# Moving the feed-forward stages one head pair earlier in a fused attention and feed-forward layer

**Trace summary.** One profiled execution on the slowest core, in us unless ns is written; L12 is line 12 of the kernel. 1 busy time (PEld: TensorE's weight loads), 2 busy tenths in 40 slices (PEclk: granted clock), 3 DMA queues, 4 the chain that ended last, 5 costly groups with the idle time before them and its releaser, 6 DMA issues.

```text
span 3452.9 us, 27899 instructions; the slowest of 8 cores (3428.1 to 3452.9 us)
## 1 busy us (share of the span) xinstructions
PE 1861.0 (54%) x7360; PEld 579.8 (17%) x7360; DVE 1454.5 (42%) x2455; ACT 1685.0 (49%) x1721; POOL 162.1 (5%) x256
## 2 busy tenths in 40 slices
PE   0463452067777677681405453423777776867604
PEld 0121220011122122120202220200111211212201
DVE  2244544301534634625424544441116265373463
ACT  0135545467775756651102544553777566566301
POOL 0000011100000000000000010001000000000000
PEclk9975786589889889896757776756888998988857
DMA  5411211262322413302062121017223042141211
GB/s 83 104 49 31 55 37 37 55 124 56 80 52 67 117 28 91 92 14 61 13 134 52 46 61 31 24 32 139 68 68 86 21 117 66 40 126 45 48 26 37
DMA packets 325787, 217.11 MB, mean 63 GB/s; under 512 B 276224, under 2 KB 284544, under 8 KB 325632
## 3 DMA queue, kind: packets, MB, share of 16 engines
q1 hardware_dynamic: 287488, 109.87, 14.2%
q0 software_dynamic: 38144, 105.45, 12.5%
HBM read 169.03 MB, written 42.21 MB: 61 GB/s over the span
## 4 chain that ended last, share of the span: by engine, by line
DVE 27%; ACT 27%; PE 23%; DMA 10%; issue 7%; SPq 4%; DVEq 1%; ACTq 0%; POOL 0%; POOLq 0%
ACT pool L1103 14%; PE psc L646 3%; DVE dump L371 3%; DVE dump L368 3%; PE psc L681 3%; DVE pool L861 3%; DMA pool<-s_vaug 3%; PE psc L945 3%; PE psc L920 3%; DMA pool<-x 2%; PE p_attA L1045 2%; ACT pool L508 2%; ACT pool L537 2%; ACT pool L511 2%; ACT pool L540 2%
## 5 line engine op out<-in xcount | busy, mean ns | idle before, releaser
L1103 ACT ACTIVATE pool<-psc 128x1024 bf16<-128x1024 f32 x1024 | 1049.1, 1024 | 556.7 <-PE psc L1085 477.3
L1045 PE MATMUL p_attA<-pool 128*65 128x512 bf16 x1024 | 427.8, 418 | 399.8 <-ACT pool L1103 245.8
L1078 PE MATMUL psc<-pool 64*128 64x512 bf16 x1024 | 417.6, 418 | 94.7 <-DMA pool<-s_vaug 94.7
L1053 PE MATMUL p_attB<-pool 128*65 128x512 bf16 x1024 | 425.9, 416 | 0.0
L1108 DVE CAST pool<-p_attA 1x512 bf16<-1x512 f32 x64 | 43.8, 685 | 894.8 <-PE p_attB L1053 872.7
L1085 PE MATMUL psc<-pool 64*128 64x512 bf16 x1024 | 417.7, 418 | 0.0
L461 PE MATMUL psc<-dump,ones_bf 128*128 128x512 bf16 x64 | 35.7, 585 | 435.5 <-DVE dump L455 435.5
L895 PE MATMUL psc<-pool,w_sb 128*128 128x512 bf16 x512 | 133.6, 419 | 247.8 <-DVE smc L884 239.9
L681 PE MATMUL psc<-w_sb,pool 128*128 128x512 bf16 x512 | 155.6, 473 | 173.6 <-DVE pool L696 173.1
L1045 PEld LDWEIGHTS p_attA<-pool 128*65 128x65 bf16 x1024 | 114.5, 112 | 723.5 <-issue 723.5
L1078 PEld LDWEIGHTS psc<-pool 64*128 64x128 bf16 x1024 | 91.3, 94 | 552.9 <-issue 552.9
(11 more groups left out here) (128 smaller groups left out, 2409.4 us busy)
## 6 DMA issues: line engine op xcount, KB each, us to landing
pool<-s_vaug SPq DMA_DIRECT2D x64, 520.0 KB, 4.6
pool<-s_kfm SPq DMA_DIRECT2D x64, 512.0 KB, 3.3
pool<-x POOLq DMA_DIRECT2D x8, 2048.0 KB, 9.6
pool<-x POOLq DMA_DIRECT2D x32, 512.0 KB, 3.6
out<-pool POOLq DMA_DIRECT2D x32, 512.0 KB, 2.9
s_vaug<-pool POOLq DMA_DIRECT2D x32, 260.0 KB, 2.3
s_qfm<-pool POOLq DMA_DIRECT2D x32, 256.0 KB, 4.4
s_kfm<-pool POOLq DMA_DIRECT2D x32, 256.0 KB, 4.6
```

Source lines behind the costliest of these rows:

```text
L1045: T(lambda t, c=c, po=po, vof=vof: t.matmul(p_attA[0:65, :], vsl[:, vof:vof + 65], PT[:, po:po + 512], start=(c == 0), stop=(c == 15), ski ...
L1053: tk = T(lambda t, c=c, po=po, vof=vof: t.matmul(p_attB[0:65, :], vsl[:, vof + 65:vof + 130], PT[:, po + 512:po + 1024], start=(c == 0), s ...
L1078: T(lambda t, kof=kof, qof=qof, reg=reg: t.matmul(psc[:, reg:reg + 512], Ksl[0:64, kof:kof + 128], Qsl[0:64, qof:qof + QB], start=True, st ...
L1103: lambda s, reg=reg, po=po: s.activation(PT[:, po:po + 1024], psc[:, reg:reg + 1024], AF.Exp, scale=0.125),
```

**Timings so far.**

| | before |
|---|---|
| median of 2 runs | 3464.8 us (3445.67 to 3483.93) |
| profiled execution, its own time | 3454.46 us |
| its span in the profile (slowest core) | 3452.9 us |
| TensorE busy | 1861.0 us (54%) |
| ScalarE busy | 1685.0 us (49%) |
| VectorE busy | 1454.5 us (42%) |
| GpSimd busy | 162.1 us (5%) |
| spans of the 8 cores | 3428.1 to 3452.9 us |
| mean granted TensorE clock | 0.796 to 0.802 |

**Computes.**

```python
def _L0_attn_ref(x, z_q, b_q, z_k, b_k, w_v, b_v):
    Q = poincare_fully_connected(x, z_q, b_q, C)
    K = poincare_fully_connected(x, z_k, b_k, C)
    V = x @ w_v.T + b_v
    ...
    scores = jnp.einsum('bhqd,bhkd->bhqk', Qh, Kh) / np.sqrt(D_K).astype(np.float32)
    probs = jax.nn.softmax(scores, axis=-1)
    out = jnp.einsum('bhqk,bhkd->bhqd', probs, Vh)
...
    xr = mu_r * x + (1.0 - mu_r) * x_prev
    xk = mu_k * x + (1.0 - mu_k) * x_prev
    r = jax.nn.sigmoid(jnp.einsum('btc,dc->btd', xr, W_r))
    k = jnp.einsum('btc,dc->btd', xk, W_k)
    k_act = jnp.square(jax.nn.relu(k))
    out = r * jnp.einsum('btc,dc->btd', k_act, W_v)
...
x = x + _layernorm(_L0_attn_ref(_layernorm(x, axis=-1), ...), axis=-1)
x = x + _layernorm(_L0_ffn_ref(_layernorm(x, axis=-1), ...), axis=-1)
```

**Modification.** The call of each stage of the pending block is moved. The r product follows the mixing behind pair 3, in front of pair 4; the k product follows pair 4 instead of pair 5; the v product follows pair 5 instead of pair 6. `emit_ffn2`, which transposes the product and reduces it for the layer norm, follows pair 6; before, it was also emitted behind pair 6, directly after the v product. The last stage stays behind pair 7. The drain at the end of a sequence is not touched.

```diff
             for pr in range(8):
                 if pr == 0 and pend_b is not None:
                     emit_bndA_y(pend_b)
-                if pr == 7 and pend_b is not None:
-                    emit_ffn2(pend_b)
                 sl = pr % 2
                 for c in range(16):
...
                     elif pr == 3:
                         emit_bndD(pend_b)
+                        emit_ffn1R(pend_b)
                     elif pr == 4:
-                        emit_ffn1R(pend_b)
+                        emit_ffn1K(pend_b)
                     elif pr == 5:
-                        emit_ffn1K(pend_b)
+                        emit_ffn1V(pend_b)
                     elif pr == 6:
-                        emit_ffn1V(pend_b)
+                        emit_ffn2(pend_b)
                     elif pr == 7:
                         emit_ffn3(pend_b)
```

**Outcome.** The kernel now needs 3.6% more time.

| | before | after |
|---|---|---|
| median, all runs | 3447.69 us (10 runs, 3440.28 to 3483.93) | 3581.23 us (11 runs, 3564.73 to 3610.59) |
| ratio | 1 | 1.0363, 95% interval 1.0336 to 1.0390 |
| span of the profiled run, slowest core | 3452.9 us (core 4) | 3565.7 us (core 5) |
| TensorE busy | 1861.0 us | 1846.3 us |
| ScalarE busy | 1685.0 us | 1687.0 us |

The kernel became slower by 3.6%. The ratio is taken from undisturbed runs alone and the medians from all, which is why the medians stand a little further apart. By the ratio the kernel after takes 1.0363 x 3448 = 3573 us, 125 us more; the medians themselves lie 134 us apart. The work is the same: no engine's busy time grew by more than 2 us.

What follows compares the result with a forecast made beforehand. TensorE's strict program order was taken to bound the attention half: 22.5 lost, 1.5 regained, 1 for slow clock, leaving 22 us per block; 6 x 22 = 132, and 3465 + 132 = 3597 us, range 3560 to 3625.

Steps and rivals of the forecast that it cites:

- The main cause: Attention half: r product directly behind the mixing, ahead of pair 4, leaves TensorE and ScalarE still about 27.3 us per block.
- the four copies of pair 3: VectorE begins mixing only behind these copies, so it runs from 974.3 to 998.3 us; pair 3 was over before 971.2.
- The net loss of 22.5 us a block: Each block with attention: new standstill of about 27.3 us, with the old wait of 4.8 us for mixed tiles gone.
- The reduction moved off pair 7's copies: Feed-forward output's reduction moves behind pair 6's copies: gives back at most ScalarE's 2.0 us wait, taken as 1.5 per block.
- The slow clock after the rest: TensorE after the longer rest in each block: slow clock may cost 1 us more.
- The strongest rival: Rests raise TensorE's granted clock afterwards, saving some 16 us per block, giving 3501 us; chance of within 2% was 0.05.

**Why the prediction was right.**

The prediction was 3597 us, 132 us more than before, with a range of 3560 to 3625. The kernel became slower by 3.6%, which is 125 us on 3448, to a median of 3581 us. The forecast of 3597 started from 3465 us, the median of the two runs known then, one of which had taken 3484; the median of ten is 3448, and 132 us on that give 3580. So almost all of the 16 us between 3597 and 3581 comes from the starting point, and the 132 us are what has to be judged.

In each of six blocks of 512 queries (three per sequence) TensorE computes eight head pairs and, between them, the products of the block before. The first of these, the r product, reads tokens that VectorE mixes behind pair 3.

**The main cause.** TensorE works in the order in which its instructions stand. Placing the r product directly behind the mixing, ahead of head pair 4, makes TensorE and ScalarE stand idle while VectorE mixes. The wait is 27.5 us in the first of the six blocks, where it was 4.8 us before with pair 4 under the mixing (27.2 to 27.6 and 4.2 to 5.7 us over all six):

```profile
985.37 6.86 PE L895 MATMUL psc<-pool,w_sb 128*128 128x512 bf16 x23 [27.51 <-DVE smc L884]
```

With that one call moved and all others left, the kernel took 3575.2 us (1.0388 of before). With it alone put back behind pair 4 and everything else left in its new place, it took 3417.6 us (0.9917). With all calls in their new place but an r product that reads the unmixed tile and so doesn't wait, it took 3359.5 us (0.9746). So neither the order by itself nor the earlier k and v products cost time; the wait does. With the r product waiting for its own half of the mixing alone, the wait shrank to 15.5 us and the kernel took 3470.8 us (1.0101).

The Trainium skill says the same of the order ("TensorE: Matmul & The Clock Gate", section "Step-by-step: what each phase is for"): only the weight loads are pulled ahead, the matmuls stay in program order. The trace agrees: pair 4's inputs don't depend on the mixing, yet no matmul of it ran in the 27.5 us.

**Why the mixing could not start sooner.** The prediction read that VectorE takes up the mixing only behind the four copies of pair 3. It held. VectorE was idle for 15.38 us and then copied from 958.11 to 961.15 us; the mixing followed, until 985.12 us, nearly 24 us long. The wait is thus the copies and the mixing in full. Whether the mixing could be emitted ahead of these copies, in VectorE's 15.38 us of idle time, no run tested.

**The net loss of 22.5 us a block.** This term was right: 27.5 - 4.8 = 22.7 us in the block shown, and 164.6 - 29.2 = 135.4 us in the six blocks of the two slowest cores, against 6 x 22.5 = 135. (In the whole run the waits for the mixing grew by 130.5 us, since those of the two drains fell by 4.9.)

**The reduction moved off pair 7's copies.** Forecast as a gain of 1.5 us a block. From pair 6's copies to pair 7's, with the v product between, took 34.7 us before in the first block and 35.2 as the mean of six; pair 5's to pair 6's, with the same product, take 33.8 after. That is a gain of 0.9 us in the first block and 1.3 in the mean, and the pair that now stands alone, at 22.4 us in the mean, pays little or nothing for the reduction. No run moves the reduction by itself.

**The slow clock after the rest.** Forecast as a loss of 1 us a block, and there was none. From the first matmul of the r product to the copies of the next pair took 43.0 us before (998.50 to 1041.50) and 42.1 after (985.37 to 1027.46) in the first block. That block flatters the change: over six blocks on core 5 the stretch took 41.4 to 43.0 us before, mean 42.4, and 41.5 to 43.0 after, mean 42.2. The old wait of 4.8 us had already brought the clock down. The r product's first windows in the kernel before:

```profile
998.50:1003.00 4.50, 4.50 (x11) 1.61 (x12) 2.58 (x4) 0.69 (x2) 0.49 (x1) 0.50 0.00 0
1003.00:1008.00 5.00, 5.00 (x21) 2.12 (x20) 0.00 (x0) 3.81 (x6) 0.00 (x0) 0.87 0.00 0
1008.00:1013.00 5.00, 4.50 (x21) 1.75 (x20) 0.00 (x0) 4.41 (x7) 0.00 (x0) 1.00 0.00 0
```

0.50 is the lower level, 1.2 GHz, and 1.00 the upper, 2.4 GHz. After a rest of 4.8 us the clock was 0.50 in the first 4.5 us and 0.87 in the next 5; after a rest of 27.5 us it was 0.60 and then 1.00. So the longer rest cost no more than the short one. Without any rest (the r product on the unmixed tile) the clock was 1.00 in the r product's windows and the same stretch lasted 40.7 us (959.00 to 999.68), 40.4 in the mean of six.

**The sum.** 22.7 - 0.9 - 0.9 = 20.9 us in that block. As means of six blocks on core 5 the terms are 22.4 (a wait of 27.4 us where it was 5.1), -1.3 and -0.2, together 20.9, and the blocks grew by 20.5 us each. The forecast had 22. The clock term, off by 1.2 us, is the largest part of the excess of 1.5 us; over six blocks that makes 9 us, the forecast's 132 against 123 in the trace.

**The strongest rival** was that the rests raise the granted clock afterwards and give back 16 us a block. They did not. The mean clock of the profiled run's cores went from 0.796 to 0.802 down to 0.788 to 0.790, as the long waits count at a low clock (0.58 in the mixing window). What decides is the clock outside the waits, and there the stretch with the r product took 42.2 us where it had taken 42.4, and those with the k and v products 34.5 and 33.8, where they had taken 34.4 and, with the reduction, 35.2.

**What to carry to other kernels.**

Before a dependent stage is moved earlier in a program that every engine runs in order, look at what now stands between its producer and its consumer. Here 22 us of independent attention work stood there and hid most of 24 us on VectorE, and the move swapped a 4.8 us wait for one of 27.5. Two products whose inputs are ready, one whose result is taken out of PSUM slowly (r, by three ScalarE steps a chunk) and one whose isn't (k, by VectorE), may be worth placing next to each other. With r and k together behind pair 4 and the v product and the reduction one pair early, the kernel took 28 us less than before. By the trace 18 us of that lie in the stretches of the r and k products; this was not run by itself.

**What I had not expected.**

- A rest of 4.8 us was enough to send TensorE's granted clock from 1.00 to 0.50 for at least the next 4.5 us of unbroken matmuls, and the rest of 27.5 us did no worse (0.60). Without a rest the stretch from the r product's first matmul to the next copies took 40.7 us, with the long one 42.1, so the slow restart costs 1.4 us in this block and about 2 us in the mean of six, after a short rest as after a long one (40.4 against 42.4 and 42.2).
- ScalarE's sigmoids hold back the pair behind the r product by 4.8 us in the kernel before and 4.7 after, in a wait of an attention matmul for its exponential. The k product in between brought that to 1.1 us, in a kernel 0.8% faster than before.
- The two drains (the last block of each sequence, with no attention beside it), which no call of the change touches, gave 37 us when the r product read the unmixed tile, as the mixing stands on the path there with nothing to hide it. A forecast of 3411 us that left them out met 3359.5.
